# Last stage of a gated time-mix and expert kernel: groups 1 and 2 prepared with one tile per bank, and the first product placed directly behind its sum

## The chip, the cores and the metric

The kernel runs on one core of a Trainium2 chip. The metric is the device time of one execution in microseconds, lower is better.

## The reference

The input x has 4 x 1024 tokens of 256 channels in fp32. With xn = layernorm(x), the kernel computes

```
s   = xn + ((S * first + K) * V * sigmoid(R)) @ Wo.T       # time mix: K, V, R are products of shifted mixtures,
                                                           # S is a decaying running sum of K over time
h   = silu(xn @ sw_gate) * (xn @ sw_up)                    # shared expert, 128 wide
g   = silu( h @ sw_down + w1 * y_e1 + w2 * y_e2 )          # y_e: output of the token's two chosen experts of eight
out = x + s * g
```

The last two lines are what this case is about: for each token the shared expert's output and the two weighted expert outputs are added, silu is taken, and the result is multiplied with s and added to x.

## The kernel before

The 4096 tokens are 32 tiles of 128; 4 tiles are a group, so there are 8 groups. The program is written out by hand for each engine, with semaphores between them; each engine runs its list in order. The earlier stages are: layernorm, router and shared gate and up products; the time mix, group by group; and the expert stage, in which tokens sorted by expert go through PE in 71 tiles and come back to memory (`expert_rows`) by indirect DMAs from the GpSimd queue. The diff touches the last stage only.

When the expert stage is over, SP (line 334) loads the expert outputs back in token order: group 0 in four transfers of 256 KB, each other group in one of 1024 KB, into six slots (`y_slots`, which reuse `wx_hi` for even and `wx_lo` for odd groups). The loads of groups 6 and 7 reuse slots 0 and 1, so they wait for `first_done` and `sum_set` of groups 0 and 1 (lines 342 and 343). Each row holds both expert outputs of a token.

For each tile two matmuls of 128x256 go to PSUM. `shared_part` (line 1320) is h times the shared down weights and starts the sum; it needs nothing from memory. `first_part` (line 1324) adds the first expert's output by a diagonal matrix of its weights; it waits for the group's load. Each of them shows as a pair of matmul records in the profile. PSUM has 8 banks of 512 fp32; a tile takes 256, half a bank. Within one bank a new start must not come before the tile started earlier in it is complete. `group_banks` says where a group lies: before, groups 0 and 1 have a bank for each tile (0 to 3 and 4 to 7), the later groups two tiles per bank: group 2 in banks 0 and 1, 3 in 2 and 3, 4 in 4 and 5, 5 in 6 and 7, 6 in 0 and 1, 7 in 2 and 3.

Ahead of the group loop PE runs the shared parts of groups 0 and 1 in two equal turns (the second writes the same again), while the last expert tiles are still on their way. Then, for each group: a wait on `gated_set` (that the group that lay in these banks has been read for the last time), the shared part where it isn't there yet, the first part.

The rest of the stage for each group is: DVE's `gate_sum` (line 1032, 4 instructions: adds the second expert's output times its weight, in PSUM), ACT's silu in place (line 679), DVE's `gate_product` (line 1041: times s, out of PSUM into `rows`, counts `gated_set`), GpSimd's addition of x (line 454), SP's write of the group (line 347). DVE's order before is: sum 0, sum 1, product 0, sum 2, product 1, sum 3, product 2 and so on; the last group is done in halves (lines 1032, 1050, 1053), which write by line 351. x has been loaded again during the expert stage.

Of the kernel before, what the change touches and what calls it, by code (L numbers as in the profile page):

```python
# [38 lines left out]
BATCH, SEQ, C = 4, 1024, 256  # L39
# [5 lines left out]
GT = GROUP // P  # L45
GROUPS = TOKENS // GROUP
# [47 lines left out]
def gated_time_mix_kernel(nc, x, vectors, bias, router, wo, wr_wv_wk, expert_w, out):  # L94
# [6 lines left out]
    with ExitStack() as ctx:  # L101
# [3 lines left out]
        def sem(name):  # L105
            return ctx.enter_context(nc.semaphore(name))
# [103 lines left out]
        bank = ctx.enter_context(nc.psum_tensor("bank", [P, 8, GROUP], F32))  # L210
# [58 lines left out]
        gated_set, weights_set = sem("gated_set"), sem("weights_set")  # L269
# [5 lines left out]

        def group_banks(g):

            if g < 2:
                return bank[:, GT * g:GT * (g + 1), 0:C]
            at_ = 2 * ((g + 2) % 4)  # L280
            return bank[:, at_:at_ + 2, :].rearrange("p b (t c) -> p (b t) c", c=C)

        def sum_of(g, t):
            return group_banks(g)[:, t]
# [174 lines left out]
        def _(act):  # L459
# [216 lines left out]
            def gate_silu(part, tiles, g):  # L676
                act.wait_ge(sum_set, part + 1)
                there = group_banks(g)[:, tiles]
                nc.scalar.activation(there, there, ACT.Silu).then_inc(silu_y_set, 1)  # L679
# [102 lines left out]
        def _(dve):  # L782
# [9 lines left out]
            def statistics(first_, end):  # L792

                for c, (start_, _) in enumerate(CHUNKS):
                    if start_ == first_:
                        dve.wait_ge(x_in[c], 16)
                for t in range(first_, end):
                    nc.vector.bn_stats(stats[:, t, :], rows[:, t, 0:C]).then_inc(norm_set, 1)  # L798
# [229 lines left out]
            def gate_sum(part, tiles, g):  # L1028

                dve.wait_ge(first_done, part + 1)  # L1030
                for t in tiles:
                    ins = nc.vector.scalar_tensor_tensor(sum_of(g, t), y_slots[g % 2][:, g // 2 % (Y_SLOTS // 2), t, C:2 * C],  # L1032
                                                         weight2[:, g * GT + t:g * GT + t + 1], sum_of(g, t),
                                                         ALU.mult, ALU.add)
                ins.then_inc(sum_set, 1)

            def gate_product(g):

                dve.wait_ge(silu_y_set, g + 1)
                row = rows[:, g * GT:(g + 1) * GT, 0:C]  # L1040
                nc.vector.tensor_tensor(row, group_banks(g), row, ALU.mult).then_inc(gated_set, 1)

            last = GROUPS - 1
# [9 lines left out]
                nc.vector.tensor_tensor(to, group_banks(last)[:, tiles], to, ALU.add).then_inc(last_out_set, 1)  # L1053

            dve.wait_ge(s_set, GROUPS)
            for g in range(last):
                gate_sum(g, range(GT), g)
                if g >= 1:
                    gate_product(g - 1)


            dve.wait_ge(x_again_in, 16 * GROUPS)
# [8 lines left out]
        def _(pe):  # L1071
# [246 lines left out]
            def shared_part(g, t, alone=False):  # L1318
                tile = g * GT + t
                nc.tensor.matmul(sum_of(g, t), h_all[:, tile * P:(tile + 1) * P], shared_down[:], start=True, stop=alone)  # L1320

            def first_part(g, t):
                y_landed(g, t)
                mm = nc.tensor.matmul(sum_of(g, t), diagonals[:, g * GT + t, :],  # L1324
                                      y_slots[g % 2][:, g // 2 % (Y_SLOTS // 2), t, 0:C], start=False, stop=True)
                if t == GT - 1 or g == GROUPS - 1 and t % 2 == 1:
                    mm.then_inc(first_done, 1)
# [5 lines left out]
            for turn in range(2):  # L1333
                if turn == 0:
                    pe.wait_ge(e_lo_set, SORTED_TILES)
                    pe.wait_ge(e_h_set, SORTED_TILES)
                for t in range(GT):
                    shared_part(0, t, turn == 0)
                if turn == 0:
                    pe.wait_ge(e_hlo_set, SORTED_TILES)  # L1340
                    for b in range(2):
                        pe.wait_ge(e_y_set[b], (SORTED_TILES + 1 - b) // 2)
                for t in range(GT):
                    shared_part(1, t, turn == 0)
            for g in range(GROUPS):
                if g >= 2:
                    pe.wait_ge(gated_set, g // 2 if g < 6 else g - 3)
                for t in range(GT):
                    if g >= 2:
                        shared_part(g, t)  # L1350
                    first_part(g, t)

# [33 lines left out]
```

## Time and profile before

| | us |
|---|---|
| median of 3 runs | 367.03 |
| lowest to highest | 366.66 to 368.02 |
| the profiled execution | 365.86 |
| its span, first to last instruction | 364.1 |
| PE busy | 313.9 (86%) |
| DVE busy | 275.0 (76%) |
| ACT busy | 212.3 (58%) |
| GpSimd busy | 192.4 (53%) |

The profile is of one execution, with times from the start of its span. PE is TensorE's matmuls, PEld its weight loads, DVE VectorE, ACT ScalarE, POOL GpSimd, SPq the queue from which most transfers are issued. Shares of the whole span average over stages with quite different limits; the last stage, from about 312 us on, has to be read by itself.

### The profile page before, as it was taken

Reading aid. Unit: us, or ns where it says so; the run is one execution under the profiler, and the core shown is the slowest. Engines: PE = TensorE matmul, PEld = TensorE weight load, DVE = VectorE, ACT = ScalarE, POOL = GpSimd, SP = SyncE. Lnnn points to the kernel's source line nnn. Section 1 sums busy time; section 2 is a strip of 40 time slices with the busy share of each in tenths; the row PEclk is TensorE's granted clock in tenths of the full one; section 3 lists DMA queues with packets and bytes.
Section 4 is the critical chain, followed back from the end, with each engine's and each line's share of the span. In section 5 each row is a group of like instructions: output and inputs, shape, how many; then the busy total and the mean of one; then the engine's idle time right before and its main releaser. Section 6 shows DMA issues by size and latency. Waiting matters only on the chain.

```text
span 364.1 us, 6438 instructions
## 1 busy us (share of the span) xinstructions
PE 313.9 (86%) x1695; PEld 236.5 (65%) x1695; DVE 275.0 (76%) x721; ACT 212.3 (58%) x514; POOL 192.4 (53%) x198
## 2 busy tenths in 40 slices
PE   5499986974999999999985999999999999759950
PEld 5276664532555556566545899999999998537840
DVE  3858888899988989989894678787777885043890
ACT  2689796817848659657412877777777764011230
POOL 3214164006787876877760466666666667102670
PEclk9689998997899999999996999999999999968995
DMA  7988997002222212112132176777677763599453
GB/s 231 375 361 264 291 294 186 1 0 73 103 72 96 81 61 102 58 66 96 71 101 77 44 206 203 227 233 217 194 234 229 226 203 105 153 391 387 165 171 117
DMA packets 44096, 61.59 MB, mean 169 GB/s; under 512 B 4637, under 2 KB 35232, under 8 KB 43808
## 3 DMA queue, kind: packets, MB, share of 16 engines
q1 hardware_dynamic: 37152, 44.32, 39.4%
q0 software_dynamic: 6480, 16.85, 12.6%
q8 instruction: 16, 0.26, 0.3%
q14 instruction: 16, 0.13, 0.1%
q10 hardware_dynamic: 432, 0.02, 0.1%
HBM read 30.76 MB, written 31.33 MB: 171 GB/s over the span
## 4 chain that ended last, share of the span: by engine, by line
PE 57%; DVE 25%; ACT 5%; issue 5%; DMA 4%; POOL 1%; SPq 0%; ACTq 0%; DVEq 0%; POOLq 0%
PE bank L1169 14%; PE bank L1076 9%; PE bank L1077 9%; PE bank L1078 9%; PE bank L1274 5%; PE bank L1324 4%; PE bank L1320 3%; PE bank L1293 2%; DVE stats L798 2%; DMA wx_lo<-expert_rows 2%; DVE in_lo L840 2%; DMA router_f<-router 2%; DVE wx_lo L832 1%; DVE scratch L947 1%; DVE bank L1032 1%
## 5 line engine op out<-in xcount | busy, mean ns | idle before, releaser
L429 POOL DMA_INDIRECT sorted_rows<-rows,place x64 | 67.8, 1060 | 42.9 <-issue 42.6
L441 POOL DMA_INDIRECT expert_rows<-scratch,dest x71 | 69.9, 985 | 37.7 <-issue 22.3
L1169 PE MATMUL bank<-scratch,wa 128*128 128x512 f32 x96 | 45.8, 622 | 2.9 <-DVE scratch L918 2.6
L1076 PE MATMUL bank<-wx_hi,in_hi 128*128 x142 | 46.2, 325 | 0.3 <-DVE in_lo L998 0.3
L998 DVE TENSOR_TENSOR in_lo<-bank,in_hi 128x256 fp32r<-128x256 f32 x71 | 30.0, 422 | 14.3 <-ACT in_hi L653 12.9
L1078 PE MATMUL bank<-wx_hi,in_lo 128*128 x142 | 40.1, 282 | 0.0
L1077 PE MATMUL bank<-wx_lo,in_hi 128*128 x142 | 40.0, 282 | 0.0
L658 ACT ACTIVATE scratch<-bank 128x128 f32<-128x128 f32 x71 | 19.8, 278 | 23.8 <-PE bank L1078 23.8
L1169 PEld LDWEIGHTS bank<-scratch,wa 128*128 128x128 f32 x96 | 18.4, 200 | 22.6 <-issue 19.6
L1169 PE MATMUL bank<-xring,wa 128*128 128x512 f32 x64 | 29.7, 596 | 2.7 <-ACT scratch L579 1.8
L1004 DVE TENSOR_TENSOR scratch<-bank,scratch 128x128 f32<-128x128 f32 x71 | 20.7, 292 | 13.1 <-ACT scratch L658 6.4
L679 ACT ACTIVATE bank<-bank 128x1024 f32<-128x1024 f32 (+1 forms) x9 | 8.2, 913 | 37.6 <-DVE bank L1032 37.6
L1274 PE MATMUL bank<-ident,xring 128*128 128x128 f32 x142 | 27.6, 276 | 2.2 <-DMA xring<-sorted_rows 1.5
L653 ACT CAST in_hi<-bank 128x256 fp32r<-128x256 f32 x71 | 26.6, 375 | 3.5 <-PE bank L1274 3.5
L575 ACT CAST mid_hi<-scratch 128x512 fp32r<-128x512 f32 x16 | 9.9, 619 | 32.0 <-DVE scratch L947 32.0
L1076 PE MATMUL bank<-wo_hi,mid_hi 128*128 128x256 f32 x64 | 24.6, 384 | 4.3 <-DVE mid_lo L951 4.3
L1076 PEld LDWEIGHTS bank<-wx_hi,in_hi 128*128 128x128 f32 x142 | 26.8, 188 | 1.7 <-issue 0.9
L1077 PEld LDWEIGHTS bank<-wx_lo,in_hi 128*128 128x128 f32 x142 | 26.9, 190 | 0.1
L1078 PEld LDWEIGHTS bank<-wx_hi,in_lo 128*128 128x128 f32 x142 | 26.7, 188 | 0.0
L379 POOL TENSOR_TENSOR rstd<-tmp_a,rstd 128x4 f32<-128x4 f32 x8 | 8.7, 1092 | 33.9 <-DVE tmp_a L821 33.9
L1076 PE MATMUL bank<-wx_hi,mid_hi 128*128 x71 | 26.0, 366 | 0.2 <-DVE mid_lo L1008 0.2
L416 POOL TENSOR_TENSOR rows<-scratch,rows 128x1024 f32<-128x1024 f32 x8 | 17.4, 2180 | 16.0 <-ACT scratch L586 15.9
(185 smaller groups left out, 889.5 us busy)
## 6 DMA issues: line engine op xcount, KB each, us to landing
sorted_rows<-pad_row SPq DMA_DIRECT2D x1, 9159.0 KB, 34.3
xring<-sorted_rows SPq DMA_DIRECT2D x71, 129.0 KB, 2.4
rows<-x SPq DMA_DIRECT2D x8, 512.0 KB, 8.6
wx_lo<-expert_rows SPq DMA_DIRECT2D x4, 1024.0 KB, 12.8
scratch<-expert_w SPq DMA_DIRECT2D x2, 1536.0 KB, 12.2
wx_hi<-expert_rows SPq DMA_DIRECT2D x3, 1024.0 KB, 15.1
scratch<-x SPq DMA_DIRECT2D x5, 512.0 KB
out<-scratch SPq DMA_DIRECT2D x5, 512.0 KB, 2.9
```

The lines of the kernel that those rows point to most:

```text
L416: nc.gpsimd.tensor_tensor(row, y_new.rearrange("p (t c) -> p t c", t=GT), row, ALU.add).then_inc(s_set, 1)
L429: nc.gpsimd.indirect_dma_start(sorted_rows, bass.IndirectOffsetOnAxis(ap=place[:, t:t + 1], axis=0), rows[:, t, :], None).then_inc(scatter ...
L441: nc.gpsimd.indirect_dma_start(expert_rows, bass.IndirectOffsetOnAxis(ap=dest[:, r:r + 1], axis=0), yring[:, r % YRING, :], None, bounds_c ...
L653: nc.scalar.copy(in_hi[:, u % 2, 0:C], bank[:, u % 2, 0:C]).then_inc(e_hi_set, 1)
L658: nc.scalar.activation(silu_t[:, (u - 1) % 2, :], bank[:, 2 + (u - 1) % 2, 0:INNER], ACT.Silu).then_inc(e_silu_set, 1)
L998: nc.vector.tensor_tensor(in_lo[:, u % 2, 0:C], bank[:, u % 2, 0:C], f32(in_hi[:, u % 2, 0:C]), ALU.subtract).then_inc(e_lo_set, 1)
L1004: nc.vector.tensor_tensor(h_t[:, (u - 1) % 2, :], bank[:, 2 + (u - 1) % 2, INNER:2 * INNER], silu_t[:, (u - 1) % 2, :], ALU.mult).then_inc ...
L1076: nc.tensor.matmul(out_ap, hi_l, hi_r, start=first_, stop=False)
L1077: nc.tensor.matmul(out_ap, hi_l, lo_r, start=False, stop=False)
L1078: return nc.tensor.matmul(out_ap, lo_l, hi_r, start=False, stop=last_)
L1169: mm = nc.tensor.matmul(bank[:, bank_no, :], wa[:, w, k, d * P:(d + 1) * P], mixed[:, k * GROUP:(k + 1) * GROUP], start=k == 0, stop=k == ...
L1274: mm = nc.tensor.transpose(bank[:, u % 2, k * P:(k + 1) * P], xring[:, slot, k * P:(k + 1) * P], ident[:])
```

## The change

`group_banks` gives only group 0 a bank per tile (0 to 3). From group 1 on a group has two tiles per bank: group 1 in banks 4 and 5, 2 in 6 and 7, 3 in 0 and 1, 4 in 2 and 3, 5 in 4 and 5, 6 in 6 and 7, 7 in 0 and 1. The two turns ahead of the loop run the shared parts of group 0 and those of tiles 0 and 2 of groups 1 and 2, that is of the first tile in each of their banks; the shared parts of tiles 1 and 3 are in the loop, behind the first part of the tile that shares the bank. The wait on `gated_set` stands ahead of groups 3 to 7 and no longer ahead of group 2: groups 3 and 4 wait for one product, 5 for two, 6 for three, 7 for four. On DVE the order is sum 0, product 0, sum 1, sum 2, product 1, sum 3, product 2 and so on.

```diff
--- before.py
+++ after.py
@@ -275,9 +275,9 @@
 
         def group_banks(g):
 
-            if g < 2:
-                return bank[:, GT * g:GT * (g + 1), 0:C]
-            at_ = 2 * ((g + 2) % 4)
+            if g == 0:
+                return bank[:, 0:GT, 0:C]
+            at_ = 2 * ((g + 1) % 4)
             return bank[:, at_:at_ + 2, :].rearrange("p b (t c) -> p (b t) c", c=C)
 
         def sum_of(g, t):
@@ -1053,10 +1053,13 @@
                 nc.vector.tensor_tensor(to, group_banks(last)[:, tiles], to, ALU.add).then_inc(last_out_set, 1)
 
             dve.wait_ge(s_set, GROUPS)
-            for g in range(last):
+
+            gate_sum(0, range(GT), 0)
+            gate_product(0)
+            gate_sum(1, range(GT), 1)
+            for g in range(2, last):
                 gate_sum(g, range(GT), g)
-                if g >= 1:
-                    gate_product(g - 1)
+                gate_product(g - 1)
 
 
             dve.wait_ge(x_again_in, 16 * GROUPS)
@@ -1340,13 +1343,14 @@
                     pe.wait_ge(e_hlo_set, SORTED_TILES)
                     for b in range(2):
                         pe.wait_ge(e_y_set[b], (SORTED_TILES + 1 - b) // 2)
+                for g in (1, 2):
+                    for t in (0, 2):
+                        shared_part(g, t, turn == 0)
+            for g in range(GROUPS):
+                if g >= 3:
+                    pe.wait_ge(gated_set, max(1, g - 3))
                 for t in range(GT):
-                    shared_part(1, t, turn == 0)
-            for g in range(GROUPS):
-                if g >= 2:
-                    pe.wait_ge(gated_set, g // 2 if g < 6 else g - 3)
-                for t in range(GT):
-                    if g >= 2:
+                    if g >= 3 or g >= 1 and t % 2 == 1:
                         shared_part(g, t)
                     first_part(g, t)
```

## Rows read from the trace of the kernel before

**Rows 1.** The page: the span, the chain's shares by engine.

```profile
span 364.1 us, 6438 instructions
...
PE 57%; DVE 25%; ACT 5%; issue 5%; DMA 4%; POOL 1%; SPq 0%; ACTq 0%; DVEq 0%; POOLq 0%
```

**Rows 2.** The chain in order of time, last stage: start us, us, what.

```profile
313.88 7.71 DMA wx_lo<-expert_rows
...
321.63 3.79 PE bank L1324 x8
...
331.45 0.85 PE bank L1320 x2
...
333.70 0.43 PE bank L1320 x2
...
347.55 1.66 DVE bank L1032 x4
...
355.01 0.69 DVE tables L1053
```

**Rows 3.** Timeline, 319 to 341 us: start, us, instruction, idle before and releaser.

```profile
319.81 1.66 DVE L1032 SCALAR_TENSOR_TENSOR bank<-wx_hi,weight,bank 128x256 f32<-128x256 f32 x4 [12.54 <-PE bank L1324]
321.51 1.01 ACT L679 ACTIVATE bank<-bank 128x1024 f32<-128x1024 f32 x1 [13.65 <-DVE bank L1032]
325.44 1.67 DVE L1032 SCALAR_TENSOR_TENSOR bank<-wx_lo,weight,bank 128x256 f32<-128x256 f32 x4 [3.97 <-PE bank L1324]
327.02 1.22 DVE L1041 TENSOR_TENSOR rows<-bank,rows 128x1024 f32<-128x1024 f32 x1
328.29 0.70 PE L1320 MATMUL bank<-shared_down,h_all 128*128 128x256 f32 x2 [2.88 <-DVE rows L1041]
328.39 2.17 POOL L454 TENSOR_TENSOR scratch<-scratch,rows 128x1024 f32<-128x1024 f32 x1 [17.62 <-DVE rows L1041]
333.53 0.60 PE L1320 MATMUL bank<-shared_down,h_all 128*128 128x256 f32 x2
337.19 1.66 DVE L1032 SCALAR_TENSOR_TENSOR bank<-wx_lo,weight,bank 128x256 f32<-128x256 f32 x4 [0.66 <-PE bank L1324]
```

**Rows 4.** Stretches: length, busy time of five engines, PEclk, DMA share, GB/s.

```profile
318.86:325.44 6.58, 4.63 (x10) 2.65 (x9) 1.66 (x4) 1.01 (x1) 0.00 (x0) 0.50 1.05 396
325.44:328.29 2.85, 0.00 (x0) 0.00 (x1) 2.79 (x5) 1.01 (x1) 0.00 (x0) 0.98 1.05 385
328.98:332.38 3.40, 3.40 (x10) 2.69 (x9) 0.00 (x0) 0.00 (x0) 1.58 (x1) 0.50 1.05 387
332.38:347.53 15.15, 15.15 (x71) 13.34 (x71) 11.16 (x20) 4.03 (x4) 7.08 (x4) 1.00 0.65 233
```

**Rows 5.** SP's issues in order of time: loads of groups 2, 3, 4, 7, first write.

```profile
314.35 0.51 SPq L334 DMA_DIRECT2D wx_hi<-expert_rows  x1
314.90 0.51 SPq L334 DMA_DIRECT2D wx_lo<-expert_rows  x1
315.45 1.82 SPq L334 DMA_DIRECT2D wx_hi<-expert_rows  x1
...
327.19 0.36 SPq L334 DMA_DIRECT2D wx_lo<-expert_rows  x1
330.59 0.38 SPq L347 DMA_DIRECT2D out<-scratch  x1
```

**Rows 6.** The same five issues: engine, size, us from issue to landing.

```profile
wx_hi<-expert_rows SPq DMA_DIRECT2D x1, 1024.0 KB, 9.9
wx_lo<-expert_rows SPq DMA_DIRECT2D x1, 1024.0 KB, 13.6
wx_hi<-expert_rows SPq DMA_DIRECT2D x1, 1024.0 KB, 15.8
...
wx_lo<-expert_rows SPq DMA_DIRECT2D x1, 1024.0 KB, 12.0
out<-scratch SPq DMA_DIRECT2D x1, 512.0 KB, 9.9
```

## The prediction

> **What bounds the kernel now.** I read the page first: the span is 364.1 us, and PE makes up 57% of the chain that ended last [rows 1]. The diff touches only the last stage, so the rest of the reading is there. The chain in order of time [rows 2] shows how this stage hangs together: one transfer lands (313.88 + 7.71 = 321.59 us), PE adds group 1 (321.63, 3.79 us), DVE sums it (325.44, 1.67 us) and does the product of group 0 (327.02, 1.22 us), PE goes on at 328.29 [rows 3], and from there the chain is PE alone, one pair of matmul records (one 128x256 product of one tile) after the other, to 347.53. Then DVE ends it: from the sum of group 6 at 347.55 to the last addition, 355.01 + 0.69 = 355.70, 8.15 us. What lies behind that (the last write and the closing of the program) is 364.1 - 355.7 = 8.4 us.
>
> Inside this PE stretch two things are not full work. First the hole: the timeline [rows 3] has PE's row of 328.29 behind 2.88 us of idle time released by DVE L1041, the product of group 0. That product could not run sooner in this order: DVE stood waiting in the sum of group 1 (3.97 us idle, released by PE), although the silu of group 0 was done at 321.51 + 1.01 = 322.52. Second the clock [rows 4]: the granted TensorE clock is 0.50 (1.2 GHz) from 318.86 to 325.44, full (2.4 GHz) in the hole, where PE does nothing with it, then 0.50 again from 328.98 to 332.38, and 1.00 from there to the end. What PE did before: the first fall followed a patchy stretch of waiting for transfers, the rise came with PE gapless since 321.63, the second fall came at the end of the hole, the second rise after 4.1 us of gapless work. One tile product takes 0.85 us on the chain at the low level and 0.43 at the high one [rows 2].
>
> **The change, part by part.** *The matmuls.* Before, each of the two turns ahead of the loop writes 4 products of group 0 and 4 of group 1; after, 4 of group 0 and two each of groups 1 and 2: 8 and 8, so nothing is added there, and the waits ahead of them are the same ones. In the loop, from the landing of group 1 to the first product of group 3, there were 4 (group 1) and 8 (group 2), in all 12; after, 6 and 6, again 12. I cost the regrouping of banks for DVE and ACT at nothing: their operands keep shape and count.
>
> *The hole.* After, groups 1 and 2 lie in banks 4 to 7, which group 0 doesn't use, so PE waits on `gated_set` for the first time ahead of group 3, and for product 0 alone. That product now stands directly behind sum 0 (319.81 + 1.66) and waits for the silu only: 322.55, and with the 1.22 us of [rows 3] it ends at 323.8, five microseconds before PE asks for it. DVE's added wait on that silu is 1.1 us long; behind it stands sum 1, which PE doesn't release before 326.3. Hidden; it would cost only if sum 1 were ready before 323.8.
>
> PE after, at tile products of 0.85 and 0.43 us: from 321.63 four at half rate, 3.40, to 325.03. The fifth has 0.41 us left at half rate until the clock rises at 325.44 (PE's work up to there is gapless in both kernels, so I let it rise there), that is 48% of it; the other 52% take 0.22, to 325.66. Seven more at 0.43 make 3.01: group 3 starts at 328.67. Before, it started at 333.53 [rows 3]. The gain is 4.86 us: 1.65 of it is the second low stretch (3.40 us at half rate, [rows 4]) and 3.2 the hole with the emptying of PE around it.
>
> *What is late next.* From group 3 on PE runs 8 products, 3.45 us, per group as before (from 333.53, [rows 3], 3.45 us a group), so groups 4 to 7 start at 332.1, 335.6, 339.0 and 342.5. Three things could hold them. (a) The banks: group 5 needs product 1, group 6 product 2, group 7 product 3. Sum 1 ends at about 328.0, sum 2 (from 328.9) at 330.6, product 1 at 331.7; sum 3 from 332.3, product 2 to 335.2; product 3 to 338.6. All are over 3.5 us early. (b) DVE: a sum and a product are 1.66 + 1.22 = 2.9 us a group against PE's 3.45. (c) The loads. By issue time plus landing [rows 5, 6] group 2 is there at 324.25, group 3 at 328.5, 4 at 331.25 and 7 at 339.2; groups 5 and 6, whose two rows aren't shown, follow the same pattern at 333.9 and 336.7. PE asks for them (with the first part, one product behind the group's start where a shared product stands ahead) at 326.1, 329.1, 332.6, 336.0, 339.4 and 342.9. Slack 1.9, 0.6, 1.3, 2.1, 2.7 and 3.7 us: the loads come near being the bound at group 3 and fall back after it. The load of group 7 waits for sum 1, which ends at 328.0 and no longer 327.1; it lay 12.0 us in the queue in any case [rows 6], and even with the whole 0.85 added it lands at 340.1, 2.8 ahead of its need.
>
> *SP and POOL.* SP is past its last load at 328.4; product 0 is early, so POOL's addition of 2.17 us [rows 3] is done at 326.0, and the write of group 0 goes out at 328.4 where it went at 330.59, that of group 1 at 333.9. They stand behind all loads in SP's order. In the trace the first write took 9.9 us to land [rows 6], at 340.5, behind the load of group 7: it did not overtake. I take nothing for it; the other end is its whole size ahead of a load, 512 KB at 387 GB/s [rows 4] = 1.35 us, of which 0.6 us is slack at group 3: 0.75 us lost. The Trainium skill, DMA: Bandwidth & Descriptors, "Issuing engines are not separate DMA queues", says that transfers run on the same 16 engines and interleave with each other; taken literally for these writes the sum would lose those 0.75 us, while the row of the first write speaks for order.
>
> *The tail.* DVE's 8.15 us from sum 6 on hang on PE, ACT's silus and POOL as before and move with them.
>
> **Sum.** 364.1 - 4.86 = 359.2 us of span; the profiled execution took 365.86 us, so 361.0. That execution is 1.17 under the median of 367.03, so against the median 367.03 - 4.86 = 362.2 us.
>
> **Rivals.**
> 1. *The clock doesn't give its share.* The clock's changes needn't fall at the same place in each execution. If in the timed executions of before the low stretch behind the hole is short or missing, or if in the new kernel the rise comes one such stretch (3.40 us) later, 1.65 us are missing and the gain is 3.2 us: 363.8. For it: the hole is only 2.9 us, and the first rise took 3.8 us of gapless work, the second 4.1, so its place floats. Against: this one execution shows the fall. The Trainium skill, TensorE: Matmul & The Clock Gate, "What's actually happening", has the same kernel starting with 6, 11 or 14 slow matmuls from one execution to the next; by that the 1.65 us would be there in some executions and not in others, and no second execution in this trace can show it.
> 2. *The loads become the bound.* If the load of group 3 lands 1.35 to 2 us later relative to PE, PE stands at group 3 for 0.75 to 1.4 us: gain 3.5 to 4.1, time 363.2. If the hole is a wait for data under another name (load of group 2 later than 328 where the trace has 324.25) the gain goes to nothing: 367. That is also the case in which the change doesn't do what it says: PE stands at the same place and waits for something else.
> 3. *Slower: the clock falls inside the long gapless stretch.* PE then pays 0.42 us more for each tile product. The place is from group 3 on, 40 products to the end; all of them low cost 16.8 us, less the gain +11.9: 379. It decides from 12 more low products (4.86 / 0.42), that is a low stretch of ten microseconds. Against it: 15 us of the same gapless pattern ran at 1.00 throughout [rows 4], and the new kernel has fewer pauses ahead of it than the old.
>
> **Chances.** Forecast (gain 4.2 to 5.4) 0.60; rival 1 0.20; rival 2 with a gain of 1.9 to 4.1 0.09, with less than that 0.07; rival 3 and anything else that makes it slower 0.04. The measurement of this kernel can tell about 0.5%, 1.8 us, from no change; rivals 1 and the first half of 2 still lie beyond it. So faster 0.88, same 0.08, slower 0.04. The range: 361.0 at the lower end (a rise of the clock up to 1.1 us' worth of products earlier, or a median as good as the profiled execution), 364.6 at the upper (rival 1 and a late load of 0.75 together).
>
> **What would show it.** PE's rows of L1320 and L1324 without idle time between 321.6 and 346 (the released-by-DVE 2.88 us gone); the product L1041 of group 0 at 322.6, ahead of the sum of group 1 at 326.3 and no longer 325.4; the clock at 0.50 once instead of twice in this stage; the sum of group 3 at 332.3 and no longer 337.19; the last DVE row ending at 350.8. Wrong would be: idle PE released by a load of wx_lo at group 3 (rival 2), a clock of 0.50 after 326 (rivals 1 and 3), or a DVE tail longer than 8.15 us.

## The result and the profile after

| | before | after |
|---|---|---|
| median | 367.27 (4 runs, 366.66 to 368.02) | 361.47 (4 runs, 361.31 to 363.43) |
| ratio, with 95% interval | | 0.9871 (0.9844 to 0.9899) |
| span of the profiled execution | 364.1 | 359.5 |

The forecast was 362.2 us, a gain of 4.86. By the ratio the gain is 4.7 us, between the two spans 4.6, between the two medians of the table 5.8; more on this spread at the end of the part on the forecast. The changed code's lines on PE stand three lower: L1323 is the shared part (before L1320), L1327 the first part (before L1324).

First the chain of the kernel after in order of time: start us, us, what.

```profile
313.56 8.24 DMA wx_lo<-expert_rows
...
321.84 1.22 PE bank L1327 x2
323.06 0.85 PE bank L1323 x2
323.92 1.71 PE bank L1327 x4
325.62 0.48 PE bank L1323 x2
326.11 0.86 PE bank L1327 x4
...
342.98 1.66 DVE bank L1032 x4
...
350.44 0.69 DVE tables L1053
```

Where before the chain went PE, DVE sum, DVE product, PE [rows 2, 3], it is now PE without a break from the landing of group 1 to the sum of group 6.

The timeline of the kernel after, same columns as [rows 3], around the hole that was:

```profile
320.32 1.66 DVE L1032 SCALAR_TENSOR_TENSOR bank<-wx_hi,weight,bank 128x256 f32<-128x256 f32 x4 [13.35 <-PE bank L1327]
...
323.06 1.23 DVE L1041 TENSOR_TENSOR rows<-bank,rows 128x1024 f32<-128x1024 f32 x1 [1.07 <-ACT bank L679]
...
326.37 0.59 PE L1327 MATMUL bank<-wx_hi,diagonals 128*128 128x256 f32 x2
326.57 1.66 DVE L1032 SCALAR_TENSOR_TENSOR bank<-wx_lo,weight,bank 128x256 f32<-128x256 f32 x4 [2.29 <-PE bank L1327]
...
328.96 0.59 PE L1323 MATMUL bank<-shared_down,h_all 128*128 128x256 f32 x2
...
332.62 1.66 DVE L1032 SCALAR_TENSOR_TENSOR bank<-wx_lo,weight,bank 128x256 f32<-128x256 f32 x4 [0.66 <-PE bank L1327]
```

Product 0 stands ahead of sum 1, waits 1.07 us for the silu and is done at 324.29, when PE is in the middle of group 1. PE's first row of group 2, at 326.37, has no bracket: it waited for nothing. Group 3 starts at 328.96, behind 12 tile products and 7.12 us after the first of group 1 (321.84); before it took 333.53 - 321.63 = 11.90 us [rows 3]. That is 4.78 us. From there to sum 6 both kernels take 14.02 us (328.96 to 342.98, before 333.53 to 347.55), and 0.2 us go to this execution's later start of group 1: 4.57 us at sum 6, and 4.6 between the spans.

Stretches of the kernel after: length, busy time of the engines, PEclk, DMA share, GB/s.

```profile
321.84:325.40 3.56, 3.56 (x8) 2.86 (x9) 1.36 (x2) 1.01 (x1) 0.96 (x1) 0.50 1.05 388
325.50:328.69 3.19, 3.19 (x16) 2.83 (x15) 1.66 (x4) 0.42 (x1) 1.11 (x1) 0.98 1.05 387
328.69:342.98 14.29, 14.29 (x68) 12.57 (x67) 11.17 (x21) 4.62 (x5) 7.12 (x4) 1.00 0.92 334
```

The first low stretch is still there; the second one of [rows 4], 328.98 to 332.38 at 0.50, is gone, and PE is busy in all three stretches for their whole length.

### The profile page after: what moved, and what is told of

It is laid out like the page before. It is cut to its first block, busy times and chain, and to the rows that moved or that the text cites. A ratio compares the mean times of both kernels' runs of the same rounds, so it can differ in the third digit from the quotient of the medians.

```text
span 359.5 us, 6438 instructions
## 1 busy us (share of the span) xinstructions
PE 312.6 (87%) x1695; PEld 235.7 (66%) x1695; DVE 275.2 (77%) x721; ACT 212.5 (59%) x514; POOL 192.4 (54%) x198
## 4 chain that ended last, share of the span: by engine, by line
PE 61%; DVE 22%; ACT 4%; DMA 4%; issue 4%; POOL 2%; SPq 0%; DVEq 0%; POOLq 0%; ACTq 0%
PE bank L1172 16%; PE bank L1079 10%; PE bank L1080 10%; PE bank L1081 10%; PE bank L1277 5%; PE bank L1327 3%; PE bank L1323 3%; DVE stats L798 2%; DMA wx_lo<-expert_rows 2%; PE bank L1296 2%; DVE in_lo L840 2%; DVE wx_lo L832 1%; DVE scratch L961 1%; DVE scratch L947 1%; DMA rows<-x 1%
## 5 line engine op out<-in xcount | busy, mean ns | idle before, releaser
L1172 PE MATMUL bank<-xring,wa 128*128 128x512 f32 x64 | 29.7, 596 | 2.5 <-ACT scratch L579 1.6
```

Of the source, the lines that this page charges most:

```text
L1172: mm = nc.tensor.matmul(bank[:, bank_no, :], wa[:, w, k, d * P:(d + 1) * P], mixed[:, k * GROUP:(k + 1) * GROUP], start=k == 0, stop=k == ...
```

## The experiments

The spans of single executions differ by when group 1's load lands, which has nothing to do with the edits. So beside the ratios I compare one length in every trace: from PE's first product of group 1 to the end of DVE's last row, called the stage below. It is one execution of each kernel, where the ratio is over all of them. The last column is the time from that first product to the rise of the clock from 0.50 to 1.00.

| trace | first product of group 1 | end of DVE's last row | stage, us | clock rises after, us |
|---|---|---|---|---|
| before [rows 2] | 321.63 | 355.70 | 34.1 | 3.9 |
| changed | 321.84 | 351.13 | 29.3 | 3.8 |
| changed, again | 321.70 | 350.83 | 29.1 | 4.1 |
| changed, third time | 320.62 | 349.63 | 29.0 | 3.2 |
| banks alone | 322.02 | 352.23 | 30.2 | 4.5 |
| order alone | 322.14 | 351.84 | 29.7 | 4.6 |
| filled hole | 323.26 | 355.77 | 32.5 | 4.4 |
| hole put back | 319.64 | 353.50 | 33.9 | 3.9 |
| PE kept at work | 322.45 | 349.79 | 27.3 | at 1.00 throughout |

**The changed kernel again**, in both sets, as a yardstick.

> The changed kernel once more, as the yardstick of this set. The theory (the hole behind group 1 is gone, and with it the second stretch of the clock at 0.50): 4.6 to 4.9 us less than before, ratio 0.987 to 0.9875. A rival by which half of the gain was a stroke of luck of the first profiled execution: 3 us, ratio 0.992.

Measured: ratio 0.9846 (0.9810 to 0.9883), median 360.96 us.

> The changed kernel a third time, as the yardstick of this set: ratio 0.985 to 0.987.

Measured: 0.9851 (0.9806 to 0.9896), median 360.47 us. The stage is 29.1 and 29.0 us in these two profiles: against 34.1 before, 4.8 to 5.1 us less. The rival of a lucky first execution (0.992) lies outside all three intervals.

**The banks alone.** The changed kernel with DVE's old order:

```diff
-            gate_sum(0, range(GT), 0)
-            gate_product(0)
-            gate_sum(1, range(GT), 1)
-            for g in range(2, last):
+            for g in range(last):
                 gate_sum(g, range(GT), g)
-                gate_product(g - 1)
+                if g >= 1:
+                    gate_product(g - 1)
```

> The new banks and the new order on PE, but DVE's old order (sum 0, sum 1, product 0). Theory: PE no longer needs product 0 ahead of group 2, only ahead of group 3; product 0 then ends behind sum 1, at 328.2 + 1.2 = 329.4 where PE is ready for group 3 at 328.7, so PE stands for 0.7 us and the gain is about 3.9 us instead of 4.6: ratio 0.9893. Rival (it is DVE's order that brings the gain, the banks nothing): no gain, ratio 1.00. Rival (the banks bring all of it): same as the changed kernel.

Measured: 0.9881 (0.9847 to 0.9916), median 362.70 us. Timeline:

```profile
328.69 1.22 DVE L1041 TENSOR_TENSOR rows<-bank,rows 128x1024 f32<-128x1024 f32 x1
...
329.07 0.59 PE L1324 MATMUL bank<-wx_hi,diagonals 128*128 128x256 f32 x2
...
329.96 0.70 PE L1320 MATMUL bank<-shared_down,h_all 128*128 128x256 f32 x2 [0.29 <-DVE rows L1041]
```

The mechanism is as expected: the hole has moved from group 2 to group 3 and shrunk from 2.88 us to 0.29, because the six products of group 2 that stand in the loop no longer wait for product 0 and fill the time. Group 3 starts at 329.96, where one product of 0.43 us behind the row of 329.07 would have put it at 329.50: 0.46 us late, of which the profile shows 0.29 as idle. The 0.7 us expected took product 0's end (329.4) from the changed kernel's profile but PE's start of group 3 (328.7) from the forecast; in that profile it is 328.96, which makes 0.4. The stage is 30.2 us, 3.9 less than before and 0.9 to 1.2 more than with the whole change; of these, 0.46 is the wait, and 0.3 to 0.6 that the clock rose late (4.5 us after the first product of group 1, in the three profiles of the changed kernel 3.8, 4.1 and 3.2). The rival of no gain (1.00) is out: the banks without the order bring most of the gain. The interval overlaps that of the changed kernel, so that the banks alone are a little slower is shown by PE's wait in the trace and not by the timing.

**The order alone.** The kernel before, with only this on DVE (old banks, old order on PE):

```diff
-            for g in range(last):
+            gate_sum(0, range(GT), 0)
+            gate_product(0)
+            gate_sum(1, range(GT), 1)
+            for g in range(2, last):
                 gate_sum(g, range(GT), g)
-                if g >= 1:
-                    gate_product(g - 1)
+                gate_product(g - 1)
```

> The old banks and the old order on PE, with DVE's new order (sum 0, product 0, sum 1). Theory: product 0 ends at 324.3, before PE is through with the 4 products of group 1 (about 325.3), so group 2 follows without a hole and the gain is that of the changed kernel, 4.6 us; group 4 now waits for product 1 (332.0) where PE is ready at 332.1, so at most some tenths are lost: ratio 0.987 to 0.988. Rival (the prepared tiles and the new banks are what closes the hole): no gain, ratio 1.00.

Measured: 0.9842 (0.9804 to 0.9879), median 361.62 us. Timeline:

```profile
321.83 1.23 DVE L1041 TENSOR_TENSOR rows<-bank,rows 128x1024 f32<-128x1024 f32 x1 [1.07 <-ACT bank L679]
322.14 3.78 PE L1327 MATMUL bank<-wx_lo,diagonals 128*128 128x256 f32 x8 [3.16 <-DMA wx_lo<-expert_rows]
...
325.72 1.06 PE L1323 MATMUL bank<-shared_down,h_all 128*128 128x256 f32 x2
```

Product 0 is done at 323.06 and PE goes from group 1 straight into group 2 at 325.72, in the old banks. So the order by itself is the whole change as far as timing can tell: the rival that needs the prepared tiles is out. Nor do the banks alone bring nothing: the two edits remove the same wait, each by itself (4.4 us of the stage by the order, 3.9 by the banks, 4.8 to 5.1 by both), and their gains don't add. The stage is 29.7 us, some half a microsecond more than with the whole change. PE has no wait in it after 322.14, not even at group 4, which in these banks needs product 1 (it ends at 331.46 + 1.22 = 332.68, group 4 starts at 333.14); what differs is the clock, which rose 4.6 us after the first product of group 1 here, and 3.2 to 4.1 us after it in the changed kernel.

**The clock's share.** The kernel before, with three idle-time products of PE in the hole. They go into unused halves of banks 0 to 2, nothing reads them; PE starts them when silu 0 is through, and product 0 waits for them:

```diff
             for g in range(last):
                 gate_sum(g, range(GT), g)
+                if g == 1:
+                    dve.wait_ge(filled, 1)
                 if g >= 1:
                     gate_product(g - 1)
...
             for g in range(GROUPS):
+                if g == 2:
+                    pe.wait_ge(silu_y_set, 1)
+                    for t in range(3):
+                        mm = nc.tensor.matmul(bank[:, t, C:2 * C], h_all[:, t * P:(t + 1) * P], shared_down[:],
+                                              start=True, stop=True)
+                    mm.then_inc(filled, 1)
                 if g >= 2:
```

> The kernel before, with three more products of PE in the hole (into the unused halves of banks 0 to 2, nothing reads them; product 0 waits for them). Group 2 starts no sooner than before. It measures the clock's share alone. Theory: the idle time shrinks from 3.2 to 1.9 us, the clock doesn't fall to 0.50 at 329, and the products of group 2 take 0.43 instead of 0.85 us: 1.65 us less, ratio 0.9955, PE's wait for product 0 still there. Rival (the clock falls all the same, or the low stretch is a matter of one execution): no gain, ratio 1.00.

Measured: 0.9935 (0.9911 to 0.9960), median 364.03 us. Stretches, columns as before:

```profile
328.73:330.05 1.32, 0.00 (x1) 0.01 (x1) 1.24 (x2) 1.01 (x1) 0.00 (x0) 1.00 1.06 389
330.05:333.81 3.76, 3.76 (x17) 3.33 (x18) 0.00 (x1) 0.00 (x0) 2.17 (x1) 1.00 1.05 385
```

Timeline, PE's first rows of groups 2 and 3:

```profile
330.05 0.70 PE L1323 MATMUL bank<-shared_down,h_all 128*128 128x256 f32 x2 [1.32 <-DVE rows L1042]
...
333.60 0.60 PE L1323 MATMUL bank<-shared_down,h_all 128*128 128x256 f32 x2
```

PE's wait for product 0 is still there, 1.32 us, but behind it the clock is 1.00 where it was 0.50 in [rows 4], and the eight products of group 2 take 333.60 - 330.05 = 3.55 us and not 333.53 - 328.29 = 5.24 [rows 3]: 1.69 us, the clock's term of 1.65. The stage is 32.5 us, 1.56 less than before, as 0.13 us are lost again: product 0 starts that much later behind the filling. What is left to the changed kernel, 3.2 to 3.5 us of the stage by its three profiles, is the idle term of 3.2. (Its span of 364.2 us equals that of before only because group 1 was there 1.6 us later, at 323.26.)

**The hole put back** into the changed kernel:

```diff
             for g in range(GROUPS):
+                if g == 2:
+                    pe.wait_ge(silu_y_set, 2)
                 if g >= 3:
```

> The changed kernel with one more wait: PE waits ahead of group 2 for the silu of group 1, as long a hole as before, from 326.1 to about 329.3, 3.2 us. Theory: the hole costs its 3.2 us and calls the clock down again for 3.4 us, which costs up to 1.65 more, so the gain is gone: ratio 0.995 to 1.00, clock 0.50 a second time from about 329. Rival (the change's gain has another source, such as the order of banks or the earlier writes): the gain of the changed kernel stays in large part, ratio 0.99 or less.

Measured: 1.0003 (0.9976 to 1.0030), median 365.95 us. Stretches:

```profile
319.64:323.50 3.86, 3.86 (x10) 3.16 (x11) 1.23 (x1) 0.01 (x1) 2.17 (x1) 0.57 1.05 393
324.20:326.98 2.78, 0.00 (x1) 0.00 (x1) 1.66 (x4) 1.01 (x1) 0.00 (x0) 1.00 1.05 389
327.00:330.35 3.35, 3.35 (x8) 2.72 (x9) 0.00 (x0) 0.00 (x0) 0.00 (x0) 0.50 1.05 388
330.40:334.00 3.60, 3.60 (x18) 3.16 (x18) 2.46 (x5) 0.76 (x1) 0.00 (x0) 1.00 1.05 387
```

This one wait takes back everything: 2.78 us of idle PE and the second stretch at 0.50 behind it, a stage of 33.9 us. New banks and new order are all in place, so neither has another source of gain that shows beyond the interval of 0.3%.

**PE kept at work.** The changed kernel, with the turns ahead of the loop run three times and six shared products written again between groups 0 and 1, to the places where they stand already:

```diff
-            for turn in range(2):
+            for turn in range(3):
...
             for g in range(GROUPS):
+                if g == 1:
+                    for n in range(6):
+                        shared_part(1 + n % 2, n // 2 % 2 * 2, n < 2)
                 if g >= 3:
```

Not shown is which of the repeated products are flagged as standing alone.

> The changed kernel, with PE kept at work while the loads of groups 0 and 1 are on their way: the turn of 8 shared products ahead of the loop is run three times, and between group 0 and group 1 six shared products of groups 1 and 2 are written again (same values, same places). Theory: the clock no longer falls to 0.50 in this stage, the first four products of group 1 take 0.43 and not 0.85 us, which would bring 1.7 us; but then PE is ready for group 3 at about 327.0, ahead of its load, which landed at 327.2 to 328.5 so far, so only 0.5 to 1.2 us of it arrive and PE shows idle time released by a load of wx_lo at group 3: ratio to the kernel before about 0.982 to 0.984 where the changed kernel has 0.985. Rival (the loads of the later groups follow with slack, nothing holds PE): the whole 1.7 us, ratio 0.980. Rival (the added products end behind the landing of group 1 and cost what they bring): ratio as the changed kernel or worse.

Measured: 0.9808 (0.9772 to 0.9844), median 359.47 us, the lowest of all kernels here; the interval touches those of the changed kernel, whose medians were 360.96 and 360.47. Stretches:

```profile
312.66:322.45 9.79, 9.76 (x46) 8.29 (x45) 1.66 (x4) 0.63 (x1) 0.00 (x0) 1.00 0.91 299
322.45:328.00 5.55, 5.55 (x27) 4.91 (x26) 3.06 (x6) 1.39 (x2) 2.17 (x1) 1.00 1.05 386
```

Its load of group 3 (issue to landing), PE's first row that needs it, and the last DVE row:

```profile
wx_lo<-expert_rows SPq DMA_DIRECT2D x1, 1024.0 KB, 12.3
...
328.06 0.59 PE L1327 MATMUL bank<-wx_lo,diagonals 128*128 128x256 f32 x2
...
349.10 0.69 DVE L1053 TENSOR_TENSOR tables<-bank,tables 128x512 f32<-128x512 f32 x1
```

The clock never falls in this stage, and it is 27.3 us, 1.7 to 2.0 less. About 0.5 of it is lost again ahead of the stage: group 1 had landed at 321.96, and the added products still ran to 322.45. Here my own expectation fell and its rival was nearer: PE found the load of group 3 there. It landed 12.3 us after its issue, at 327.4, and PE asked for it at 328.06. So even without the low stretch the loads didn't bind, with little to spare: 0.7 us, and 0.2 had PE started when group 1 landed.

## Why the forecast held, and which of its steps were off

- *The count of products.* 12 before group 3 in both kernels: held. The hole's idle term, 3.2 us: held (3.2 to 3.5 is left between the filled hole and the change, and it returned when one wait was put back).
- *The clock's term, 1.65 us*: held in size (1.69 on group 2 by the filled hole). Rival 1 held that it might be missing from the timed executions; it isn't, since filling the hole gains 0.65% of the time with group 2 still waiting for product 0. Where the rise falls does float, as that rival said: from 3.2 us after group 1's first product (third profile of the changed kernel) to 4.6 (the order alone), which moved the stage by up to 0.7 us. No profile shows the 1.65 us missing altogether, but of the kernel before there is only one.
- *Group 3's start*: 328.67 forecast, 328.96 measured, of which 0.2 is group 1's landing. Sum 3 at 332.3, measured 332.62; DVE's last row to end at 350.8, measured 351.13; the tail from sum 6 on 8.15 us, measured the same (342.98 to 351.13).
- *Product 0*: forecast at 322.55, measured 323.06, since the last piece of group 0's load was later; DVE's added wait of 1.1 us was 1.07, hidden as forecast.
- *The loads.* Here the numbers were off, to the safe side. The profile of the kernel after has the issues of groups 3 and 7 and of the first write like this:

```profile
wx_lo<-expert_rows SPq DMA_DIRECT2D x1, 1024.0 KB, 12.6
...
wx_lo<-expert_rows SPq DMA_DIRECT2D x1, 1024.0 KB, 9.9
out<-scratch SPq DMA_DIRECT2D x1, 512.0 KB, 9.9
```

  Group 3 was there at 314.58 + 12.6 = 327.2 and not 328.5, and group 7, issued at 328.32, at 338.2: later issued by 1.1 us than before and landed 1.0 us earlier than there [rows 6]. The 12.0 us were time in a queue and not a price of the transfer, so the bound of 0.85 us for the later issue was no cost at all. Rival 2 is out: no idle time of PE is released by a load behind group 1. So is rival 3: the clock is 1.00 from 328.69 to the end of PE's long stretch at 342.98.
- *The earlier writes.* The first write was issued at 328.73 with four loads still on their way and landed at 338.6, behind the last of them; none of them came late. The write's packets are of 1 KB, the loads' larger. From 328.7 to 335.0 no packet between 512 bytes and 2 KB moved; from there to 338 they moved beside the last load's (107 of the 251 packets from 335 to 336). The Trainium skill's rule of interleaving (DMA: Bandwidth & Descriptors, "Issuing engines are not separate DMA queues") had a price of 0.75 us in the forecast. This trace shows the interleaving at the end and not the price: at group 3, where it was reckoned, it couldn't arise, since that load landed at 327.2, ahead of the write's issue, and the last load landed earlier than before.
- *What the prediction did not say* is that each half of the change would do nearly alone. It followed product 0 to its new end, 323.8, and could have seen from the same numbers that this is before the end of group 1 in the old banks too (321.63 + 3.79 = 325.4). With the order in place the banks then add nothing that timing can tell; without it they bring 3.9 us of the stage and leave a short wait. The sum was right for the two together, and the runs of each half were needed to see that they overlap.

Open: the medians of before and after stand 5.8 to 6.2 us apart in all three sets, by the ratios 4.7, 5.7 and 5.5 us; the stages 4.8 to 5.1. The interval of each set takes in the forecast's 4.86 and the stages' numbers. The executions of before spread over 4 us (364.46 to 368.54 in one set), and the slower ones tend to have the lower mean granted clock: 0.941 at 364.46, 0.925 at 368.54. The one that was profiled has 0.938, near the upper end, so the clock may well cost the kernel before more in most executions than in its only profile; no trace of a slower one was at hand, and it isn't settled. The filled hole shows such a step too: seven executions at a mean clock of 0.939 or 0.940 took 363.0 to 364.1 us, five at 0.936 took 365.2 to 366.2, and the profiled one is of the five. Why the median of 361.47 came 0.7 us under the forecast stays open with this.

## What to carry to other kernels

When an engine waits for a short operation that itself had its inputs long before, look at what stands ahead of it in its engine's list: moving the product ahead of a sum that is not ready anyway cost nothing and alone gave all of the gain that timing can tell. New buffers alone gave most of it too, by giving PE other work during the wait, and left a short wait behind. Two edits that remove the same wait don't add up. A hole in PE's work costs more than its length where the clock falls behind it: here 1.7 us on top of 3.2; three filler products saved those 1.7 by themselves, and gave 0.1 of it back. And if two edits are made together, cost each alone before the sum.

## What the runs showed of the hardware

- The granted clock fell to 0.50 behind waits of PE of 2.88 us [rows 3, 4] and 2.78 us (the hole put back), and stayed at 1.00 behind one of 1.32 us (the filled hole). Before, the fall came not at the end of the hole, as the prediction has it, but 0.7 us behind it, with PE at work again since 328.29. In the eight traces in which PE was not kept at work it also fell during or just behind the patchy wait for the loads of groups 0 and 1; in the one in which it was, it didn't fall. The low stretch around group 1 lasted 6.8 us in five traces and 3.4 in three, those behind a hole 3.4; what it costs is PE's work inside it.
- The queue of loads kept its pace, 385 to 396 GB/s in the three busy stretches of before up to 332.4 [rows 4] and 387 to 388 in those of after up to 328.7, and the load of group 7, issued 1.1 us later, landed 1.0 us earlier.
